# A six-layer local-attention pass: a floor of its own on GpSimd, and another order of the steps' work on all four engines

## The chip, the cores and the metric

The kernel runs on one core of one Trainium2 chip. The metric is device time in microseconds for one launch. The engines are named as in the profile: PE is TensorE (matmul; PEld is its weight load), DVE is VectorE, ACT is ScalarE, POOL is GpSimd, and SP is SyncE, which issues the DMAs.

## What is computed

A row of 2048 tokens of width 128 in fp32 goes through four blocks, each with a residual: softmax attention, a pass of six layers with windowed attention and a gated FFN, linear attention, and the six-layer pass again with the same weights. The change touches only the six-layer pass. One layer of it, cut from the reference (16 heads of 64; a window of 32 that looks one window back; DEPTH is 6):

```python
def l2norm(t):
    return t / jnp.maximum(jnp.linalg.norm(t, axis=-1, keepdims=True), 1e-12)

def attn_layer(x, Wqkv, qs, ksc, Wo):
    q, k, v = jnp.split(x @ Wqkv, 3, -1)
    q = l2norm(q) * qs
    k = l2norm(k) * ksc
    q = q * cos * scale + rotate_half(q) * sin * scale
    k = k * cos * inv + rotate_half(k) * sin * inv
    out = local_attention(q, k, v)
    return out @ Wo

for i in range(DEPTH):
    x = attn_layer(shift_tokens(x), ...) + x
    x = ffn_layer(shift_tokens(x), ...) + x
```

## The kernel before

`block_program` calls `softmax_attention`, `local_stack` (names begin with f), `linear_attention`, `local_stack` again (names begin with g), and `add_stack`. In `local_stack` every engine has a program of its own, written out in order; semaphores tie them together. Each runs a hardware loop over 6 layers, and in a layer (`layer`) it runs 16 tiles of 128 tokens: tiles 0 to 2 written out, tiles 3 to 12 in a hardware loop of two tiles a turn, tiles 13 to 15 written out, then two or three drain tiles between which the FFN's groups (`group`) begin.

A tile has four steps, c = 0 to 3, and n = 4t + c counts them through the layer. Step n starts one half of q or one half of k (512 columns, 8 heads) for tile t and carries older steps on. The pipeline is seven steps deep. In the order in which the work of step n passes:

- **qkv** (PE, L1168): `ps_qk` = x·W, one 512-column matmul. It waits for qh(n-2), which frees its bank.
- **sq** (ACT, L984): the square of it. **ss** (DVE, L1073): sum per head, 8 columns. **rn** (POOL, L928): ss to the power −1/2.
- **qh** (DVE, L1067), a step later: `ps_qk` times rn, with rn held at 1e12 at most. **t1**, **t2** (DVE, L1094, L1096): the two products of the rotation. **qr** (POOL, L933): their sum.
- **qkT** (PE, L1237), two steps later: four transposes of qr. **qT** (ACT, L1013) or **kT** (ACT, L1015 and L1017): its copy.
- **mask** and **scores** (PE, L1195, L1202), four steps later, into the one buffer `ps_s`. **nmx** (DVE, L1078): negative maxima. **exp** (ACT, L1002): four exponentials with sums. `ps_s` is free again behind exp.
- **recip**, **pn** (DVE, L1084, L1087), **pT** (PE, L1173: four transposes; ACT, L988: their copy), **o** (PE, L1221: values), **aT** (ACT, L1024: its copy).
- At c = 0 and 2, **v** (PE, L1185) and its copy **vt** (ACT, L994); at c = 1 the next tile's x is transposed (PE, L1157) and copied (**xT**, ACT, L976), through the same bank as v; at c = 3, **Wo** (PE, L1231: 8 products of 128 columns) of the tile two back; at the next c = 0 but one, **y** (DVE, L1063) adds the residual.

Every engine takes its instructions in the order written. The orders within a step are: PE qkv, pT, x, v, scores, o, Wo, qkT; ACT sq, pT, vt, xT, exp, qT or kT, aT; DVE y, qh, ss, nmx, recip, pn, t1, t2; POOL rn, qr.

Of the kernel before, what the change touches and what calls it, by code (L numbers as in the profile page):

```python
# [624 lines left out]
def local_stack(nc, tag, w, consts, xf, xa):  # L625
# [6 lines left out]
    with ExitStack() as ctx:  # L632
# [100 lines left out]
        pl_rn, dv_qh, dv_t2, pl_qr = (sem("pl_rn", STEPS, 2), sem("dv_qh", STEPS, 2),  # L733
# [231 lines left out]
        def _(act):  # L965
# [12 lines left out]
            def tile(L, t, q):  # L978
                for c in range(4):
                    n, b = 4 * t + c, c % 2  # L980
                    if real(t, c, 0):
# [13 lines left out]
                    if c == 1 and real(t + 1, 0, 0):  # L995
                        put_xT(L, t + 1, 1 - q)
# [54 lines left out]
        def _(dve):  # L1051
# [5 lines left out]
            def tile(L, t, q):  # L1057
                for c in range(4):
# [91 lines left out]
        def _(pe):  # L1150
# [8 lines left out]
            def tile(L, t, q):  # L1159
                known = isinstance(t, int)  # L1160
                for c in range(4):
# [536 lines left out]
```

## Time and profile before

| | |
|---|---|
| median of 3 runs | 5309.43 us (5306.88 to 5309.63) |
| the profiled execution | 5306.88 us, of which span 5304.9 us |
| mean granted PE clock over the span | 0.956 of full |
| one layer, from its first qkv to the next layer's (1670.62 to 2009.79) | 339.17 us |
| its first three tiles | 45.99 us |
| a tile of the hardware loop | 17.28 us |
| a written-out tile behind the loop | 17.03 us |

Times within the trace count from the start of the span. A timeline row gives start, duration, engine, line, operation, output and inputs with their shapes; in brackets stands how long the engine sat idle before it and what released it. An instruction may start a little before the one ahead of it on its engine ends, so what a queue costs is read from start to start. The ends of matmuls are modelled.

### The profile page before, as it was taken

The numbers are of one execution on the slowest core, as the hardware profiler recorded it, in microseconds if no ns is written. First come the engines' busy times: TensorE is split into PE (matmuls) and PEld (weight loads), VectorE is DVE, ScalarE is ACT, GpSimd is POOL, SyncE is SP. The second block draws the span as 40 slices with busy tenths as digits, with TensorE's granted clock in tenths as the row PEclk, the third lists the DMA queues.
The fourth block names the chain that finished last, engine by engine and source line by source line (L and its number), as shares of the span: only waits on it lengthen the run. The fifth ranks groups of instructions, "written<-read, shape, count | busy, mean of one in ns | idle before, by whom it ended". The sixth has DMA issues, their size and how long they took to land. (4 is left out here: it accounts for less than half of the span.)

```text
span 5304.9 us, 148219 instructions
## 1 busy us (share of the span) xinstructions
PE 4683.4 (88%) x45702; PEld 2936.7 (55%) x45796; DVE 4006.0 (76%) x8097; ACT 3640.1 (69%) x11776; POOL 2657.8 (50%) x2108
## 2 busy tenths in 40 slices
PE   5999999698998998989989767989989989899896
PEld 1333332366565665656666544665656656566665
DVE  7888886587786877868778546878868778687785
ACT  1777777586785876858768514867858768587684
POOL 3000000465665656656656404656656566566564
PEclk6999999899999999999999877999999999999998
DMA  0000000222222222222222302222222222222223
GB/s 13 1 2 1 2 1 1 85 58 73 57 59 77 59 71 59 59 77 59 65 66 59 85 5 85 60 75 56 57 78 60 71 61 56 77 60 69 66 54 93
DMA packets 332305, 288.20 MB, mean 54 GB/s; under 512 B 149102, under 2 KB 290964, under 8 KB 329748
## 3 DMA queue, kind: packets, MB, share of 16 engines
q1 hardware_dynamic: 331028, 281.93, 20.6%
q8 instruction: 254, 4.16, 0.3%
q14 instruction: 255, 2.09, 0.1%
q10 hardware_dynamic: 768, 0.02, 0.0%
HBM read 100.42 MB, written 30.41 MB: 25 GB/s over the span
## 5 line engine op out<-in xcount | busy, mean ns | idle before, releaser
L928 POOL TENSOR_TENSOR f_rn<-f_ss,f_minus_half 128x8 f32<-128x8 f32 x384 | 636.9, 1658 | 302.0 <-DVE f_ss L1073 297.1
L928 POOL TENSOR_TENSOR g_rn<-g_ss,g_minus_half 128x8 f32<-128x8 f32 x384 | 636.8, 1658 | 301.2 <-DVE g_ss L1073 296.3
L425 DVE TENSOR_REDUCE a_maxima<-a_max 128x1 f32<-128x512 f32 x1024 | 651.8, 687 | 147.4 <-PE a_max L539 110.4
L1002 ACT ACTIVATE f_ex<-f_bank,f_nmx 128x96 f32<-128x96 f32 x1536 | 502.9, 339 | 226.3 <-DVE f_nmx L1078 226.3
L1002 ACT ACTIVATE g_ex<-g_bank,g_nmx 128x96 f32<-128x96 f32 x1536 | 502.9, 339 | 226.2 <-DVE g_nmx L1078 226.2
L349 ACT ACTIVATE a_pex<-a_scores 128x512 f32<-128x512 f32 x1024 | 531.6, 606 | 159.3 <-PE a_scores L548 158.5
L933 POOL TENSOR_TENSOR g_qr<-g_t 128x512 f32<-128x512 f32 x384 | 488.4, 1272 | 269.6 <-DVE g_t L1096 269.6
L933 POOL TENSOR_TENSOR f_qr<-f_t 128x512 f32<-128x512 f32 x384 | 488.4, 1272 | 268.7 <-DVE f_t L1096 268.7
L1168 PE MATMUL g_bank<-g_wqkv,g_xT 128*128 128x512 f32 x768 | 407.9, 614 | 29.9 <-ACT g_xT L976 24.1
L1168 PE MATMUL f_bank<-f_wqkv,f_xT 128*128 128x512 f32 x768 | 407.0, 612 | 29.9 <-ACT f_xT L976 24.5
L1073 DVE TENSOR_REDUCE f_ss<-f_sq 128x8 f32<-128x512 f32 x384 | 263.5, 686 | 209.7 <-ACT f_sq L984 195.4
L1073 DVE TENSOR_REDUCE g_ss<-g_sq 128x8 f32<-128x512 f32 x384 | 263.5, 686 | 209.0 <-ACT g_sq L984 195.6
L539 PE MATMUL a_max<-a_stackT 128*128 128x512 bf16 x963 | 345.8, 396 | 22.1 <-DVE a_maxima L425 14.0
L280 POOL COPY a_v_head<-a_v_all 128x128 f32 (+1 forms) x16 | 4.6, 290 | 694.2 <-PE a_sums L557 694.2
L548 PE MATMUL a_scores<-a_stackT 128*128 128x512 bf16 x991 | 308.6, 382 | 27.3 <-ACT a_pex L349 20.2
L1002 ACT ACTIVATION_READ_ACCUMULATOR f_ex<-f_bank,f_nmx 128x1 f32 x1536 | 311.4, 203 | 0.0
L1002 ACT ACTIVATION_READ_ACCUMULATOR g_ex<-g_bank,g_nmx 128x1 f32 x1536 | 311.3, 203 | 0.0
L1237 PE MATMUL f_bank<-f_ident,f_qr 128*128 128x128 f32 x1536 | 248.3, 284 | 47.9 <-POOL f_qr L933 47.3
L1237 PE MATMUL g_bank<-g_ident,g_qr 128*128 128x128 f32 x1536 | 248.7, 285 | 47.5 <-POOL g_qr L933 46.3
L1173 PEld LDWEIGHTS f_bank<-f_ident,f_pn 128*96 128x96 f32 x1536 | 173.3, 126 | 206.7 <-DVE f_pn L1087 123.2
L1173 PEld LDWEIGHTS g_bank<-g_ident,g_pn 128*96 128x96 f32 x1536 | 172.9, 126 | 207.0 <-DVE g_pn L1087 122.9
L1067 DVE SCALAR_TENSOR_TENSOR f_qh<-f_rn,f_bank 128x512 f32<-128x512 f32 x384 | 261.5, 681 | 28.8 <-POOL f_rn L928 28.8
(238 smaller groups left out, 12000.6 us busy)
## 6 DMA issues: line engine op xcount, KB each, us to landing
f_vw<-f_vt SPq DMA_DIRECT2D x96, 384.0 KB, 4.2
g_vw<-g_vt SPq DMA_DIRECT2D x96, 384.0 KB, 4.3
f_vw<-f_vt SPq DMA_DIRECT2D x96, 256.0 KB, 3.6
g_vw<-g_vt SPq DMA_DIRECT2D x96, 256.0 KB, 3.6
f_vw<-f_vt SPq DMA_DIRECT2D x96, 128.0 KB, 2.3
g_vw<-g_vt SPq DMA_DIRECT2D x96, 128.0 KB, 2.3
f_wqkv<-in_f_Wqkv_dram SPq DMA_DIRECT2D x7, 1536.0 KB, 9.5
g_wqkv<-in_f_Wqkv_dram SPq DMA_DIRECT2D x7, 1536.0 KB, 9.3
```

The costliest lines, as they stand in the source:

```text
L349: act.activation(pex[:, kt % 2, i % NG, :], ps_s[i % 3][:], ACT.Exp).then_inc(act_ex, 1)
L425: dve.tensor_reduce(maxima[:, m // 4, m % 4:m % 4 + 1], ps_max[m % 3][:], AX.X, ALU.max).then_inc(dv_max, 1)
L539: pe.matmul(ps_max[m % 3][:], stackT[:, slot, 0, P * (m // 4):P * (m // 4) + P], stackT[:, slot, 1, GQ * (m % 4):GQ * (m % 4) + GQ], start ...
L548: pe.matmul(ps_s[i % 3][:], stackT[:, slot, 1, P * kt:P * kt + P], stackT[:, slot, 0, GQ * g:GQ * g + GQ], start=True, stop=True).then_inc ...
L928: pool.tensor_tensor(rn[:, b, :], ss[:, b, :], minus_half[:], ALU.pow).then_inc(pl_rn, 1)
L933: pool.tensor_tensor(qr[:, 1 - b, :], t1[:, 1 - b, :], t2[:, 1 - b, :], ALU.add).then_inc(pl_qr, 1)
L1002: last = act.activation(ex[:, b, u, :], ps_s[:, h, KEYS * jj:KEYS * jj + KEYS], ACT.Exp, bias=nmx[:, b, u:u + 1], accum_out=sm[:, b, u:u + 1])
L1067: dve.scalar_tensor_tensor(out=heads(qh[:, 1 - b, :]), in0=rn[:, 1 - b, :].unsqueeze(2).broadcast_to([P, 8, DH]), scalar=1e12, in1=heads(p ...
L1073: dve.tensor_reduce(ss[:, b, :], heads(sq[:, b, :]), AX.X, ALU.add).then_inc(dv_ssq, 1)
L1168: pe.matmul(ps_qk[b][:], xT[:, q, :], wqkv[:, at:at + 512], start=True, stop=True).then_inc(pe_qkv, 1)
L1173: last = pe.transpose(ps_pT[0:KEYS, P * u:P * u + P], pn[:, b, u, :], ident[:])
L1237: last = pe.transpose(ps_qkT[:, P * j:P * j + P], qr[:, b, P * j:P * j + P], ident[:])
```

## The change

The floor under ss moves: instead of holding rn at 1e12 inside qh on DVE, POOL first takes the larger of ss and 1e-24 into a new tile `sg`, waits for that, and raises sg to −1/2; qh becomes a plain product. Then the order within a step changes on three engines:

- ACT: the copy pT goes ahead of sq, and xT ahead of vt (the two are never in one step).
- DVE: nmx goes ahead of ss.
- PE: scores go ahead of x and v, and at c = 3 Wo goes ahead of o.

The waits move with their instructions and are otherwise unchanged.

```diff
+        sg = sb("sg", [P, 2, 8])
...
@@ POOL
                         pool.wait_ge(dv_ssq, upto(dv_ssq, L, n)).then_inc(own["pool"], 1)
+                        pool.tensor_scalar(sg[:, b, :], ss[:, b, :], 1e-24, None, ALU.max).then_inc(pl_sg, 1)
+                        pool.wait_ge(pl_sg, upto(pl_sg, L, n))
                         pool.wait_ge(dv_qh, upto(dv_qh, L, n - 2))
-                        pool.tensor_tensor(rn[:, b, :], ss[:, b, :], minus_half[:], ALU.pow).then_inc(pl_rn, 1)
+                        pool.tensor_tensor(rn[:, b, :], sg[:, b, :], minus_half[:], ALU.pow).then_inc(pl_rn, 1)
@@ ACT
+                    if real(t, c, 6):
+                        act.wait_ge(pe_pT, upto(pe_pT, L, n - 6))
+                        act.wait_ge(pe_o, upto(pe_o, L, n - 8))
+                        act.copy(pT[0:KEYS, b, :, :], ...).then_inc(act_pT, 1)
                     if real(t, c, 0):
                         act.wait_ge(pe_qkv, upto(pe_qkv, L, n))
                         act.wait_ge(dv_ssq, upto(dv_ssq, L, n - 2))
                         act.activation(sq[:, b, :], ps_qk[b][:], ACT.Square).then_inc(act_sq, 1)
-                    if real(t, c, 6):
-                        act.wait_ge(pe_pT, upto(pe_pT, L, n - 6))
-                        act.wait_ge(pe_o, upto(pe_o, L, n - 8))
-                        act.copy(pT[0:KEYS, b, :, :], ...).then_inc(act_pT, 1)
+                    if c == 1 and real(t + 1, 0, 0):
+                        put_xT(L, t + 1, 1 - q)
                     if c % 2 == 0 and real(t, c, 0):
                         half = c // 2
                         act.wait_ge(pe_v, upto(pe_v, L, 2 * t + half))
                         act.wait_ge(ld_vw[1 - q], upto(ld_vw[1 - q], L, (t - 1) >> 1, 48))
                         act.copy(vt[:, q, 512 * half:512 * half + 512], ps_v[:]).then_inc(act_v, 1)
-                    if c == 1 and real(t + 1, 0, 0):
-                        put_xT(L, t + 1, 1 - q)
@@ DVE
                         dve.wait_ge(pl_rn, upto(pl_rn, L, n - 1))
-                        dve.scalar_tensor_tensor(out=heads(qh[:, 1 - b, :]), in0=rn[:, 1 - b, :].unsqueeze(2).broadcast_to([P, 8, DH]),
-                                                 scalar=1e12, in1=heads(ps_qk[1 - b][:]), op0=ALU.min, op1=ALU.mult).then_inc(dv_qh, 1)
-                    if real(t, c, 0):
-                        dve.wait_ge(act_sq, upto(act_sq, L, n))
-                        dve.wait_ge(pl_rn, upto(pl_rn, L, n - 2))
-                        dve.tensor_reduce(ss[:, b, :], heads(sq[:, b, :]), AX.X, ALU.add).then_inc(dv_ssq, 1)
+                        dve.tensor_tensor(heads(qh[:, 1 - b, :]), heads(ps_qk[1 - b][:]),
+                                          rn[:, 1 - b, :].unsqueeze(2).broadcast_to([P, 8, DH]), ALU.mult).then_inc(dv_qh, 1)
                     if real(t, c, 4):
...
                         dve.tensor_reduce(nmx[:, b, :].rearrange("p (h j) -> p h j", h=2),
...
+                    if real(t, c, 0):
+                        dve.wait_ge(act_sq, upto(act_sq, L, n))
+                        dve.wait_ge(pl_rn, upto(pl_rn, L, n - 2))
+                        dve.tensor_reduce(ss[:, b, :], heads(sq[:, b, :]), AX.X, ALU.add).then_inc(dv_ssq, 1)
@@ PE, after qkv and pT
-                    if c == 1 and real(t + 1, 0, 0):
-                        transpose_x(L, t + 1, 1 - q)
-                    if c % 2 == 0 and real(t, c, 0):
-                        half = c // 2
...
-                        pe.matmul(ps_v[:], xT[:, q, :], wqkv[:, at:at + 512], start=True, stop=True).then_inc(pe_v, 1)
                     if real(t, c, 4):
...
                         last.then_inc(pe_s, 1)
+                    if c == 1 and real(t + 1, 0, 0):
+                        transpose_x(L, t + 1, 1 - q)
+                    if c % 2 == 0 and real(t, c, 0):
+                        half = c // 2
+                        pe.wait_ge(act_v, upto(act_v, L, 2 * t + half - 1))
+                        if not half:
+                            pe.wait_ge(dv_y, upto(dv_y, L, t - 3))
+                        if half and real(t + 1, 0, 0):
+                            pe.wait_ge(act_xT, upto(act_xT, L, t + 1))
+                        at = 2 * INNER + 512 * half
+                        pe.matmul(ps_v[:], xT[:, q, :], wqkv[:, at:at + 512], start=True, stop=True).then_inc(pe_v, 1)
+                    if c == 3 and real(t - 2, 0, 0):
+                        pe.wait_ge(act_aT, upto(act_aT, L, 4 * t - 5))
+                        pe.wait_ge(act_v, upto(act_v, L, min(2 * t, 2 * NT - 2) + 1 if known else 2 * t + 1))
+                        pe.wait_ge(dv_y, upto(dv_y, L, t - 3))
+                        for j in range(PAIRS):
+                            last = pe.matmul(ps_y[:, 0:P], aT[:, q, j, :], wo[:, j, :], start=(j == 0), stop=(j == PAIRS - 1))
+                        last.then_inc(pe_Wo, 1)
                     if real(t, c, 7):
...
                         last.then_inc(pe_o, 1)
-                    if c == 3 and real(t - 2, 0, 0):
...
-                        last.then_inc(pe_Wo, 1)
```

## Rows read from the trace of the kernel before

**Rows 1.** The page, part 1: busy time, share and count of each engine.

```profile
PE 4683.4 (88%) x45702; PEld 2936.7 (55%) x45796; DVE 4006.0 (76%) x8097; ACT 3640.1 (69%) x11776; POOL 2657.8 (50%) x2108
```

**Rows 2.** Stretches: length, busy PE, PEld, DVE, ACT, POOL, clock, DMA, GB/s.

```profile
1785.68:1802.96 17.28, 16.73 (x199) 11.42 (x198) 14.69 (x30) 14.38 (x53) 11.67 (x8) 1.00 0.23 57
1670.62:1716.61 45.99, 38.95 (x344) 22.07 (x344) 35.85 (x67) 30.83 (x108) 33.09 (x22) 0.95 0.28 65
1923.37:1940.40 17.03, 16.64 (x198) 11.24 (x197) 14.77 (x30) 14.25 (x53) 11.68 (x8) 1.00 0.28 63
```

**Rows 3.** Timeline of PE in that loop tile: start, duration, instruction [idle <-releaser].

```profile
1786.98 1.02 PE L1185 MATMUL f_bank<-f_wqkv,f_xT 128*128 128x512 f32 x2
...
1787.84 0.33 PE L1195 MATMUL f_bank<-f_mask_bf,f_ident_bf 128*128 128x192 bf16 x2
...
1788.59 0.69 PE L1221 MATMUL f_bank<-f_pT,f_vw 128*64 128x64 f32 x16
...
1795.58 0.11 PEld L1195 LDWEIGHTS f_bank<-f_mask_bf,f_ident_bf 128*128 128x128 bf16 x2 [0.81 <-ACT f_kT L1017]
...
1800.03 0.69 PE L1221 MATMUL f_bank<-f_pT,f_vw 128*64 128x64 f32 x16
```

**Rows 4.** Timeline of ACT in the same tile.

```profile
1788.22 0.59 ACT L994 COPY f_vt<-f_bank 128x512 f32<-128x512 f32 x1 [0.18 <-PE f_bank L1185]
...
1789.46 0.34 ACT L1002 ACTIVATE f_ex<-f_bank,f_nmx 128x96 f32<-128x96 f32 x1 [0.65 <-DVE f_nmx L1078]
...
1790.74 0.59 ACT L1013 COPY f_qT<-f_bank 128x512 f32<-128x512 f32 x1
...
1791.21 0.40 ACT L1024 COPY f_aT<-f_bank 128x256 f32<-128x256 f32 x1
...
1792.43 0.30 ACT L976 COPY f_xT<-f_bank 128x128 f32<-128x128 f32 x1
...
1793.33 0.34 ACT L1002 ACTIVATE f_ex<-f_bank,f_nmx 128x96 f32<-128x96 f32 x1 [0.60 <-DVE f_nmx L1078]
...
1797.53 0.34 ACT L1002 ACTIVATE f_ex<-f_bank,f_nmx 128x96 f32<-128x96 f32 x1 [0.27 <-DVE f_nmx L1078]
```

**Rows 5.** Timeline of DVE and POOL at c=1 of it.

```profile
1792.14 0.69 DVE L1073 TENSOR_REDUCE f_ss<-f_sq 128x8 f32<-128x512 f32 x1 [0.24 <-ACT f_sq L984]
...
1792.74 0.55 DVE L1078 TENSOR_REDUCE f_nmx<-f_bank 128x4 f32<-128x384 f32 x1
...
1793.12 1.65 POOL L928 TENSOR_TENSOR f_rn<-f_ss,f_minus_half 128x8 f32<-128x8 f32 x1 [0.46 <-DVE f_ss L1073]
...
1794.49 0.69 DVE L1096 TENSOR_TENSOR f_t<-f_qh,f_rope 128x512 f32<-128x512 f32 x1
...
1795.09 0.68 DVE L1067 SCALAR_TENSOR_TENSOR f_qh<-f_rn,f_bank 128x512 f32<-128x512 f32 x1
```

**Rows 6.** Timeline of POOL at a layer's FFN: the pair var, rstd.

```profile
1954.49 0.22 POOL L937 TENSOR_SCALAR f_var<-f_mv 128x2 f32<-128x2 f32 x1 [8.23 <-DVE f_mv L1107]
1954.79 0.71 POOL L939 TENSOR_TENSOR f_rstd<-f_var,f_minus_half 128x2 f32<-128x2 f32 x1
```

**Rows 7.** Timeline of a layer's fill: first of 18 long rn, and others.

```profile
1677.49 1.85 POOL L928 TENSOR_TENSOR f_rn<-f_ss,f_minus_half 128x8 f32<-128x8 f32 x1 [1.56 <-DVE f_ss L1073]
...
1677.76 0.69 DVE L1096 TENSOR_TENSOR f_t<-f_qh,f_rope 128x512 f32<-128x512 f32 x1
...
1679.37 0.69 DVE L1067 SCALAR_TENSOR_TENSOR f_qh<-f_rn,f_bank 128x512 f32<-128x512 f32 x1 [0.92 <-POOL f_rn L928]
...
1684.54 1.02 PE L1168 MATMUL f_bank<-f_wqkv,f_xT 128*128 128x512 f32 x2
...
1687.68 1.65 POOL L928 TENSOR_TENSOR f_rn<-f_ss,f_minus_half 128x8 f32<-128x8 f32 x1 [0.26 <-DVE f_ss L1073]
...
1688.48 0.69 DVE L1096 TENSOR_TENSOR f_t<-f_qh,f_rope 128x512 f32<-128x512 f32 x1
...
1703.28 1.02 PE L1168 MATMUL f_bank<-f_wqkv,f_xT 128*128 128x512 f32 x2
```

More of the change, by code:

```diff
@@ L732, in local_stack @@
         pe_qkv, act_sq, dv_ssq = sem("pe_qkv", STEPS), sem("act_sq", STEPS), sem("dv_ssq", STEPS, 2)
-        pl_rn, dv_qh, dv_t2, pl_qr = (sem("pl_rn", STEPS, 2), sem("dv_qh", STEPS, 2),
+        pl_sg, pl_rn, dv_qh, dv_t2, pl_qr = (sem("pl_sg", STEPS), sem("pl_rn", STEPS, 2), sem("dv_qh", STEPS, 2),
                                              sem("dv_t2", STEPS), sem("pl_qr", STEPS, 2))
@@ L980, in tile @@
                     n, b = 4 * t + c, c % 2
+                    if real(t, c, 6):
+                        act.wait_ge(pe_pT, upto(pe_pT, L, n - 6))
+                        act.wait_ge(pe_o, upto(pe_o, L, n - 8))
+                        act.copy(pT[0:KEYS, b, :, :], ps_pT[0:KEYS, :].rearrange("p (u q) -> p u q", u=4)).then_inc(act_pT, 1)
                     if real(t, c, 0):
@@ L984, in tile @@
                         act.activation(sq[:, b, :], ps_qk[b][:], ACT.Square).then_inc(act_sq, 1)
-                    if real(t, c, 6):
-                        act.wait_ge(pe_pT, upto(pe_pT, L, n - 6))
-                        act.wait_ge(pe_o, upto(pe_o, L, n - 8))
-                        act.copy(pT[0:KEYS, b, :, :], ps_pT[0:KEYS, :].rearrange("p (u q) -> p u q", u=4)).then_inc(act_pT, 1)
+                    if c == 1 and real(t + 1, 0, 0):
+                        put_xT(L, t + 1, 1 - q)
                     if c % 2 == 0 and real(t, c, 0):
@@ L1174, in tile @@
                         last.then_inc(pe_pT, 1)
-                    if c == 1 and real(t + 1, 0, 0):
-                        transpose_x(L, t + 1, 1 - q)
-                    if c % 2 == 0 and real(t, c, 0):
-                        half = c // 2
-                        pe.wait_ge(act_v, upto(act_v, L, 2 * t + half - 1))
-                        if not half:
-                            pe.wait_ge(dv_y, upto(dv_y, L, t - 3))
-                        if half and real(t + 1, 0, 0):
-                            pe.wait_ge(act_xT, upto(act_xT, L, t + 1))
-                        at = 2 * INNER + 512 * half
-                        pe.matmul(ps_v[:], xT[:, q, :], wqkv[:, at:at + 512], start=True, stop=True).then_inc(pe_v, 1)
                     if real(t, c, 4):
@@ L1224, in tile @@
                         last.then_inc(pe_o, 1)
-                    if c == 3 and real(t - 2, 0, 0):
-                        pe.wait_ge(act_aT, upto(act_aT, L, 4 * t - 5))
-                        pe.wait_ge(act_v, upto(act_v, L, min(2 * t, 2 * NT - 2) + 1 if known else 2 * t + 1))
-                        pe.wait_ge(dv_y, upto(dv_y, L, t - 3))
-                        for j in range(PAIRS):
-                            last = pe.matmul(ps_y[:, 0:P], aT[:, q, j, :], wo[:, j, :], start=(j == 0), stop=(j == PAIRS - 1))
-                        last.then_inc(pe_Wo, 1)
                     if real(t, c, 2):
```

## Prediction

> **What bounds the kernel now.** First the page: PE is busy 88% of the span, DVE 76%, ACT 69%, POOL 50% [rows 1]. That is an average over four stages, and the change touches only the two passes through `local_stack` (f and g), 12 layers of 16 tiles of 4 steps. So the second view is a table of stretches. One tile of the hardware loop (10 of 16 tiles in a layer) lasts 17.28 us and PE is busy for 16.73 of it; one of the three written-out tiles behind the loop lasts 17.03 us; the first three tiles of a layer, in which the pipeline fills, last 45.99 us together with PE busy for 38.95 [rows 2]. The first stretch runs from one qkv of c=0 to the next (1785.68 to 1802.96); PE's clock is granted in full there (1.00).
>
> The third view is the order of time in that tile, read engine by engine. I call the start of qkv at c=0 T0, and E0, E1, E2 the starts of the exponentials at c=0, 1, 2: T0+3.78, +7.65, +11.85 [rows 2, 4]. Read back from T0 of the next tile: `o`, Wo and qkT lie without a gap on PE from 1800.03 to 1802.96, 2.93 us; `o` waited for the copy of aT behind E2 (E2 to `o`: 2.50 us; exponentials, qT and aT fill 2.15 of it, 1.75 from 1789.46 to 1791.21 and 0.40) [rows 2 to 4]. E2 waits for nmx, nmx stands behind ss on DVE, ss waits for sq, and sq stands behind exp, the qk copy and aT on ACT: 4.20 us a turn, and 3.87 for E1 [rows 4, 5]. E0 hangs on PE: qkv, pT, v, mask, scores, then nmx [rows 3]. So the tile is PE from `o`(c=3) to scores(c=0), and ACT with DVE between. PE is not busy for 0.55 us of the tile [rows 2], and some of its waits are hidden under matmul ends that are modelled; read from start to start they come to about 1.0 a tile, the most that a better order can give back, 156 us over 156 steady tiles.
>
> **The change, part by part.** *Taken off or exchanged at no cost.* DVE's min with 1e12 goes out of qh. The three-operand form takes 0.68 us, a plain product of 512 columns (t2) 0.69 [rows 5]: worth 0, bounds −0.01 and +0.01.
>
> *Added on POOL.* The floor sg and a wait for it. The trace has this pair at two columns: `var` takes 0.22 us and rstd starts 0.30 after it [rows 6]. So rn starts 0.30 later after ss than before. Lower bound 0.22; upper 0.45, if the wait between them costs more inside the loop, as the nearest rows allow: 0.35 passes between the end of aT and `o` [rows 3, 4], 0.08 between the end of var and rstd [rows 6]. POOL has free time for it (11.67 busy of 17.28 [rows 2]), so only the latency of rn counts, 768 times: 0 where rn is not awaited, 0.30 where it is. The Trainium skill (GPSIMD Engine Reference, § 4.1 Engine selection) speaks against it: an elementwise maximum belongs on VectorE. By that rule the floor inside DVE's instruction is free, as the qh row bears out [rows 5]; without sg the ring below is 3.72, the fill term falls to about 0 and the sum to 5308.
>
> *DVE: nmx ahead of ss.* Nothing is added, but the ring rn → qh → nmx → ss → sg → rn now has nmx in it: 1.65 + 0.03 + 0.60 + 0.46 + 0.69 + 0.29 + 0.30 = 4.02 us a step [rows 5 to 7] (0.03 is from the end of rn at 1679.34 to qh at 1679.37). Before it was 3.26. Four turns and y's 0.2 are 16.3, under 17.28, so it does not bind as such, but it is close.
>
> *PE: scores ahead of v.* mask, the first of scores(c=0), starts at T0+1.30, behind qkv and pT, where it started at 2.16; mask and scores hold PE for 0.75 (1787.84 to 1788.59), so v goes from 1.30 to 2.05 [rows 3]. *ACT: pT before sq, xT before vt, vt before exp as before.* ACT works in order, so exp still stands behind vt, and vt behind v. From v's start to vt is 1.24 us (1786.98 to 1788.22), a copy of 512 columns lets the next ACT instruction in after 0.47 (qT to aT) [rows 3, 4]: E0 = 2.05 + 1.24 + 0.47 = T0+3.76, against 3.78. The 0.86 us that nmx gains there is eaten by vt. The Trainium skill (TensorE: Matmul & The Clock Gate, the table of the engine at its head) says that ScalarE's queue is strictly first in, first out; the trace shows the same, as vt waits 0.18 us for PE with the exponentials queued behind it [rows 4].
>
> E1: on ACT, exp, qT, aT, two copies take 2.97 to xT (1789.46 to 1792.43) and xT 0.27: E1 = T0+7.00 [rows 4]. On DVE, from mask to nmx is 1.02 (1787.84 to 1789.46 less 0.60 from nmx to exp), so nmx T0+2.32, ss 2.78, rn 4.06 to 5.71, qh 5.74, nmx 6.34, exp 6.94. So ACT bounds it, by 0.06. But two unknowns lie on the DVE side: the wait in the loop (0 to 0.15) and rn's own length. rn took 1.65 us nearly always, but 1.85 to 1.93 in the 18 cases of 384 where t2 was done 0.6 to 0.7 us ahead of its normal end (the first: t2 at 1678.45, 1677.49 + 1.65 = 1679.14), and 1.65 again where that was 0.16 (t2 at 1689.17, rn's end at 1689.33) [rows 7]. Now t2 would be done 0.35 ahead (2.58 after the start of ss against 2.93 [rows 5]): lengthening between 0 and 0.27, nearer the 0.16 case. I take 0.23 for both together: E1 = 7.17, bounds 7.00 and 7.36. That is 0.48 better than 7.65.
>
> E2: the gain goes again. mask at c=2 waits for the kT copy, 2.26 after E1 as before, but v is now behind it, no longer covering that wait: E1 + 2.26 + 0.75 + 1.24 + 0.47 = E1+4.72, where it was 4.20 [rows 3, 4]: E2 = 11.89 against 11.85.
>
> *PE: Wo ahead of `o`.* Wo now takes the wait for aT, `o` follows it; 2.50 + 2.93 as before. T0' = 17.32 against 17.28. Over 120 loop tiles +5 us, bounds 17.15 (−16) and 17.51 (+28). In the 36 written-out tiles the same sum starts from shorter releases (17.03 now [rows 2]), I take −0.1 each, −4 us, bounds −9 and +8.
>
> *The fill.* Here rn is awaited at every step and nothing covers sg. In steps 0 to 3 the ring without nmx carries the path: three rn in a row at +0.30, qkv(4) +0.9 us. From step 4 to step 9 qkv starts came 3.75 apart (13.92 and 32.66 after the layer's first) [rows 7]; the new ring allows 4.02 to 4.07, five steps, +1.6. The tile that follows recovers some 0.3 of that through earlier scores. Together +2.2 us a layer, times 12: +26. Bounds: +0.9 (the ring is hidden from step 4 on), 11 us, and +4 (rn at its long 1.92 throughout), 48 us. What is late next is qkv, then all of the layer; nothing later catches up, as the layer ends in the same drain and FFN. The drain has no sq, v or rn; Wo ahead of `o` delays one `o` by 1.9 us, under the wait for FFN's first transposes: 0, bounds 0 and 2 us a layer. SP's queue is not passed by anything; the DMA of vw is issued a tile ahead of its use.
>
> **Sum.** 5306.9 (the profiled execution, span 5304.9, 2.5 under the median of the three) + 5 − 4 + 26 = 5334; against the median, 5336. I say 5335.
>
> **The rivals.** *The ring of POOL and DVE binds everywhere* (slower by far). If rn is 1.92 at each step and the loop wait costs 0.10, the ring is 4.39, four turns and y 17.76 > 17.28: +0.48 × 156 = 75, and some 4.7 a layer in the fill, 56: about 5438. It decides from 4.27 a step on. For it: the rows of 1.85 and more; against: that rn kept 1.65 where t2 was 0.16 ahead [rows 7]. Chance 0.15.
>
> *The steady tile gains more than the fill loses* (faster). Mechanism: the release of vt behind v and of Wo behind aT. In the loop vt starts 0.22 after v's end and `o` 0.35 after aT's [rows 3, 4], but if the new neighbours let them go after 0.1 each, E0, E2 and Wo come 0.1, 0.1 and 0.2 earlier, and with ACT bounding E1 the period is 17.15 − 0.4 = 16.75: −0.53 × 120 = −64, plus 26 and −4: 5265. It decides from a period of 17.08. For it: PE is idle 1.0 a tile, and the written-out tiles are 0.25 shorter with the same work. Chance 0.13.
>
> *The change does not show.* Steady tiles 17.15, the fill half hidden: −16 − 4 + 14 is within 0.2% (11 us, about what a measurement can tell). Chance 0.13.
>
> **How the numbers follow.** My forecast with its own range 5318 to 5385 has 0.59. All cases: 5295 to 5430 leaves out most of the faster rival and the end of the slow one. Slower by over 0.2%: 0.59 + 0.15 = 0.74; within: 0.13; faster: 0.13.
>
> **What would show it.** In a loop tile of the changed kernel: period 17.2 to 17.5; vt at T0+3.3 with PE as its releaser and exp right behind it; E1 near T0+7.1, E2 near 11.9; mask at c=2 waiting 0.3 to 0.4 for kT; sg 0.22 to 0.3 us and rn 0.30 behind it. In the fill, qkv of step 9 some 2.5 us later than 32.7 after the layer's first. Wrong it would be if E0 comes well before 3.7, if rn is 1.9 in steady tiles, or if the fill is no longer than 46.5.

## Result and profile after

The changed kernel takes 5557.01 us (median of 4 runs, 5553.79 to 5559.11) against 5308.16 (4 runs beside it, 5306.01 to 5309.63): ratio 1.0469, 95% interval 1.045 to 1.0487, slower by 249 us. I had said slower, 5335, and 5430 at most.

The page of the changed kernel, part 1, and three groups of its part 5 (the columns are busy us, mean ns of one, idle time before it and what ended that):

```profile
PE 4778.2 (86%) x45702; PEld 2962.8 (53%) x45796; DVE 3995.7 (72%) x8097; ACT 3633.8 (65%) x11776; POOL 3288.9 (59%) x2876
...
L931 POOL TENSOR_TENSOR f_rn<-f_sg,f_minus_half 128x8 f32<-128x8 f32 x384 | 744.8, 1939 | 32.0
L1070 DVE TENSOR_TENSOR f_qh<-f_bank,f_rn 128x512 f32<-128x512 f32 x384 | 265.6, 692 | 370.5 <-POOL f_rn L931 370.5
L928 POOL TENSOR_SCALAR f_sg<-f_ss 128x8 f32<-128x8 f32 x384 | 219.8, 572 | 339.0 <-DVE f_ss L1083 339.0
```

ACT and DVE did as much as before, POOL 631 us more [rows 1]. That is far over 768 floors at 0.22 (169 us): a floor takes 0.57, and rn, which took 1.65 in nearly all cases [rows 5], takes 1.94 on average. DVE's qh now stands 370 us waiting for rn in f alone.

The stretches that answer to [rows 2], one loop tile and the first three tiles of a layer:

```profile
1822.35:1840.70 18.35, 17.21 (x199) 11.51 (x198) 14.61 (x30) 14.32 (x54) 15.06 (x13) 1.00 0.22 54
1714.92:1767.31 52.39, 42.03 (x344) 23.82 (x345) 35.19 (x65) 30.73 (x107) 39.60 (x33) 0.90 0.24 57
```

The tile is 1.07 us longer than 17.28. The fill shown is 6.4 longer than 45.99, but 45.99 was a short one. This is the fill of the layer ahead of it in the kernel before:

```profile
1329.99:1377.85 47.86, 41.08 (x343) 22.98 (x344) 35.94 (x67) 30.88 (x108) 33.14 (x22) 0.89 0.27 63
```

Of the 12 fills of the kernel before, five took 45.98 to 46.30 us with the clock at 0.94 or 0.95, and seven took 47.57 to 48.03 with it at 0.88 or 0.89. After, they take 52.39 to 52.83. The means are 47.13 and 52.59, so a fill is 5.5 longer. Over the 12 layers of both traces the fills are 65 us longer, the 120 loop tiles 130, and the written-out tiles behind them, up to the last qkv, 51. That is 246 of the 252 us between the two spans.

The timeline of DVE, ACT and POOL in that tile, from nmx at c=0 to the next turn (it answers to [rows 4, 5]):

```profile
1825.22 0.55 DVE L1076 TENSOR_REDUCE f_nmx<-f_bank 128x4 f32<-128x384 f32 x1
...
1825.68 0.68 DVE L1083 TENSOR_REDUCE f_ss<-f_sq 128x8 f32<-128x512 f32 x1
...
1826.48 0.56 DVE L1090 TENSOR_TENSOR f_pn<-f_ex,f_rd 128x384 f32<-128x384 f32 x1
...
1826.55 0.58 POOL L928 TENSOR_SCALAR f_sg<-f_ss 128x8 f32<-128x8 f32 x1 [0.74 <-DVE f_ss L1083]
...
1826.95 0.68 DVE L1097 TENSOR_TENSOR f_t<-f_qh,f_rope 128x512 f32<-128x512 f32 x1
...
1827.22 1.94 POOL L931 TENSOR_TENSOR f_rn<-f_sg,f_minus_half 128x8 f32<-128x8 f32 x1
...
1829.20 0.69 DVE L1070 TENSOR_TENSOR f_qh<-f_bank,f_rn 128x512 f32<-128x512 f32 x1 [0.95 <-POOL f_rn L931]
...
1829.81 0.55 DVE L1076 TENSOR_REDUCE f_nmx<-f_bank 128x4 f32<-128x384 f32 x1
...
1830.27 0.68 DVE L1083 TENSOR_REDUCE f_ss<-f_sq 128x8 f32<-128x512 f32 x1
...
1830.39 0.34 ACT L1005 ACTIVATE f_ex<-f_bank,f_nmx 128x96 f32<-128x96 f32 x1 [0.92 <-DVE f_nmx L1076]
```

From ss to ss is 4.59 us: ss to sg 0.87, sg to rn 0.67, rn to qh 1.98, qh to nmx 0.61, nmx to ss 0.46. All four turns of the tile look like this one, and 4 times 4.59 is 18.36, the tile. The ring that the prediction drew binds at every step; it is just 0.57 longer than its 4.02. The prediction had named "rn is 1.9 in steady tiles" as a sign that it was wrong, and that is what came.

### The profile page after: what moved, and what is told of

It is laid out like the page before. It is cut to its first block and busy times, and to the rows that moved or that the text cites. A ratio compares the mean times of both kernels' runs of the same rounds, so it can differ in the third digit from the quotient of the medians.

```text
span 5557.1 us, 149601 instructions
## 1 busy us (share of the span) xinstructions
PE 4778.2 (86%) x45702; PEld 2962.8 (53%) x45796; DVE 3995.7 (72%) x8097; ACT 3633.8 (65%) x11776; POOL 3288.9 (59%) x2876
## 5 line engine op out<-in xcount | busy, mean ns | idle before, releaser
L931 POOL TENSOR_TENSOR g_rn<-g_sg,g_minus_half 128x8 f32<-128x8 f32 x384 | 744.8, 1940 | 32.0
L931 POOL TENSOR_TENSOR f_rn<-f_sg,f_minus_half 128x8 f32<-128x8 f32 x384 | 744.8, 1939 | 32.0
L1070 DVE TENSOR_TENSOR f_qh<-f_bank,f_rn 128x512 f32<-128x512 f32 x384 | 265.6, 692 | 370.5 <-POOL f_rn L931 370.5
L1070 DVE TENSOR_TENSOR g_qh<-g_bank,g_rn 128x512 f32<-128x512 f32 x384 | 265.6, 692 | 370.5 <-POOL g_rn L931 370.5
L928 POOL TENSOR_SCALAR f_sg<-f_ss 128x8 f32<-128x8 f32 x384 | 219.8, 572 | 339.0 <-DVE f_ss L1083 339.0
L928 POOL TENSOR_SCALAR g_sg<-g_ss 128x8 f32<-128x8 f32 x384 | 219.8, 572 | 337.4 <-DVE g_ss L1083 337.4
```

Of the source, the lines that this page charges most:

```text
L928: pool.tensor_scalar(sg[:, b, :], ss[:, b, :], 1e-24, None, ALU.max).then_inc(pl_sg, 1)
L931: pool.tensor_tensor(rn[:, b, :], sg[:, b, :], minus_half[:], ALU.pow).then_inc(pl_rn, 1)
L1070: dve.tensor_tensor(heads(qh[:, 1 - b, :]), heads(ps_qk[1 - b][:]), rn[:, 1 - b, :].unsqueeze(2).broadcast_to([P, 8, DH]), ALU.mult).then_ ...
```

## The experiments

Twelve kernels ran. The change has three separable parts: the floor sg on POOL; DVE's order (nmx ahead of ss); the orders of PE and ACT. With the kernel before and the changed one, six of the runs give all their combinations (median us; in brackets the difference that the floor makes). The kernel before was run again beside each batch, with medians of 5305.86 to 5308.72, so differences between rows are good to a few us:

```
DVE's order  PE, ACT order   floor in qh    floor sg on POOL
old          old             5307 (before)  5337  (+29)
old          new             5552           5578  (+26)
new          old             5366           5692  (+326)
new          new             5336           5557  (+221)
```

**The floor alone**, with all orders as before:

```diff
-                        pool.tensor_tensor(rn[:, b, :], ss[:, b, :], minus_half[:], ALU.pow).then_inc(pl_rn, 1)
+                        pool.tensor_scalar(sg[:, b, :], ss[:, b, :], 1e-24, None, ALU.max).then_inc(pl_sg, 1)
+                        pool.wait_ge(pl_sg, upto(pl_sg, L, n))
+                        pool.tensor_tensor(rn[:, b, :], sg[:, b, :], minus_half[:], ALU.pow).then_inc(pl_rn, 1)
```

> The kernel before with only the floor moved to POOL (sg and its wait; qh a plain product), all orders as before. Port theory (a POOL instruction that starts while DVE runs a product of two SBUF tensors waits for the end of it): in a loop tile sg starts under nmx, which reads PSUM, and takes 0.24 us; rn starts 0.33 later and keeps some 1.65 us; qh had 0.3 us to spare, so the tile stays within 0.1 us of 17.28. In the fill, where the products t1 and t2 run right behind ss, sg takes 0.5 and rn 1.9, and a layer loses 2 to 3 us: about 5340 us (5325 to 5360). Rival (the floor costs 0.58 and rn behind a floor 1.94 of themselves, wherever they stand): qh waits at every step, the tile is over 18 us, 5450 us or more. Rival (the orders on PE and ACT cost the time): near 5308 to 5340 too.

5336.59 us, ratio 1.0055 (1.0038 to 1.0072). The loop tile stayed at 17.27; the first three tiles of a layer went from 47.13 to 48.80 on the mean of 12, and that is where 20 of the 29 us lie. Timeline of DVE and POOL in a steady step of it:

```profile
1790.32 0.69 DVE L1076 TENSOR_REDUCE f_ss<-f_sq 128x8 f32<-128x512 f32 x1 [0.23 <-ACT f_sq L987]
1790.92 0.55 DVE L1081 TENSOR_REDUCE f_nmx<-f_bank 128x4 f32<-128x384 f32 x1
1791.20 0.24 POOL L928 TENSOR_SCALAR f_sg<-f_ss 128x8 f32<-128x8 f32 x1 [0.37 <-DVE f_ss L1076]
...
1791.52 1.67 POOL L931 TENSOR_TENSOR f_rn<-f_sg,f_minus_half 128x8 f32<-128x8 f32 x1
1791.59 0.56 DVE L1090 TENSOR_TENSOR f_pn<-f_ex,f_rd 128x384 f32<-128x384 f32 x1
```

Here sg is 0.24 and rn starts 0.32 after it: the pair costs what the prediction said. The floor itself is not what costs 221.

**All the orders without the floor** (the changed kernel with the min left in DVE's qh and no sg):

```diff
-                        pool.tensor_scalar(sg[:, b, :], ss[:, b, :], 1e-24, None, ALU.max).then_inc(pl_sg, 1)
-                        pool.wait_ge(pl_sg, upto(pl_sg, L, n))
-                        pool.tensor_tensor(rn[:, b, :], sg[:, b, :], minus_half[:], ALU.pow).then_inc(pl_rn, 1)
+                        pool.tensor_tensor(rn[:, b, :], ss[:, b, :], minus_half[:], ALU.pow).then_inc(pl_rn, 1)
```

> The changed kernel with the floor put back into DVE's qh instruction: new orders on PE, ACT and DVE, no sg. Port theory: rn starts 0.87 us behind the start of ss, early in pn, and takes 1.95 to 2.0; the ring rn, qh, nmx, ss is 4.0 us a step, 16 a tile, and does not bind; the tile is 17.1 to 17.3 us as the prediction worked out for ACT, the time 5280 to 5325 us. Rival (the orders on PE and ACT cost the time): 5500 us or more. Rival (costs of POOL's own, no contention): rn 1.65 us, time 5270 to 5310.

5335.79 us, ratio 1.0054 (1.0038 to 1.0071), loop tile 17.35. Timeline of a steady step:

```profile
1795.71 0.56 DVE L1087 TENSOR_TENSOR f_pn<-f_ex,f_rd 128x384 f32<-128x384 f32 x1
1795.77 2.00 POOL L928 TENSOR_TENSOR f_rn<-f_ss,f_minus_half 128x8 f32<-128x8 f32 x1 [0.72 <-DVE f_ss L1080]
1796.19 0.69 DVE L1094 TENSOR_TENSOR f_t<-f_qh,f_rope 128x512 f32<-128x512 f32 x1
...
1796.80 0.68 DVE L1096 TENSOR_TENSOR f_t<-f_qh,f_rope 128x512 f32<-128x512 f32 x1
```

rn is long, 2.00, with no sg ahead of it, so the pair is not what makes it long. Nor is t2: it is done at 1797.48, no earlier than rn's normal end (1795.77 + 1.65 = 1797.42), where my reading of [rows 7] wanted 1.65. But rn starts just inside pn. The ring is 3.97 here (rn starts at 1791.80 and 1795.77), four turns 15.9, and doesn't bind. The time was a miss all the same, 11 us over the 5325 at most that I had expected. I had not counted that the new order gives PE itself more work: it is busy for 17.14 us of a tile where it was 16.73 [rows 2].

**The floor with DVE's order, and the changed kernel with DVE's old order.** Each moves one block:

```diff
+                    if real(t, c, 0):
+                        dve.wait_ge(act_sq, upto(act_sq, L, n))
+                        dve.wait_ge(pl_rn, upto(pl_rn, L, n - 2))
+                        dve.tensor_reduce(ss[:, b, :], heads(sq[:, b, :]), AX.X, ALU.add).then_inc(dv_ssq, 1)
                     if real(t, c, 4):
                         ...
-                    if real(t, c, 0):
-                        dve.wait_ge(act_sq, upto(act_sq, L, n))
-                        dve.wait_ge(pl_rn, upto(pl_rn, L, n - 2))
-                        dve.tensor_reduce(ss[:, b, :], heads(sq[:, b, :]), AX.X, ALU.add).then_inc(dv_ssq, 1)
```

(the second of them; the first has sg and the opposite move on the kernel before).

> The kernel before with sg on POOL and nmx ahead of ss on DVE; PE and ACT as before. Port theory: the ring of 4.59 us a step binds as in the changed kernel, tile 18.35 to 18.45 us, 5540 to 5570 us. Rival (the orders on PE and ACT cost the time): 5310 to 5350 us.

> The changed kernel with DVE's old order (ss ahead of nmx); sg on POOL and the new orders on PE and ACT stay. Port theory: sg starts under nmx (PSUM) and takes 0.24, rn about 1.65 to 1.7, the ring is 3.6 us a step: 5310 to 5350 us. Rival (the floor costs 0.58 and rn 1.94 of themselves): ring 4.2 us, sg and rn as long as in the changed kernel, 5400 us or more. Rival (orders on PE and ACT): 5500 us or more.

5691.83, ratio 1.0726 (1.0708 to 1.0744), and 5578.22, ratio 1.0513 (1.0495 to 1.0531). Both are misses, by 122 and 228 us. The first has the same ring of 4.59 and on top a step of 5.3 at c=0, where nmx also waits for scores that stand behind v: tile 19.05. The second has a tile of 18.54; its time is the one that I had given to the rival of the orders on PE and ACT. It puts the lengths back but not the time. Its timeline of a steady step:

```profile
1819.98 0.69 DVE L1076 TENSOR_REDUCE f_ss<-f_sq 128x8 f32<-128x512 f32 x1 [0.69 <-ACT f_sq L991]
1820.58 0.55 DVE L1081 TENSOR_REDUCE f_nmx<-f_bank 128x4 f32<-128x384 f32 x1
1820.86 0.24 POOL L928 TENSOR_SCALAR f_sg<-f_ss 128x8 f32<-128x8 f32 x1 [0.83 <-DVE f_ss L1076]
...
1821.18 1.67 POOL L931 TENSOR_TENSOR f_rn<-f_sg,f_minus_half 128x8 f32<-128x8 f32 x1
1821.25 0.56 DVE L1090 TENSOR_TENSOR f_pn<-f_ex,f_rd 128x384 f32<-128x384 f32 x1
```

With ss ahead of nmx the floor starts while DVE reads PSUM (nmx), and rn while DVE has nothing but the end of a small reciprocal. Both are short, although pn begins 0.07 us into rn. In this kernel 353 of f's 384 rn start under that reciprocal; all take 1.66 or 1.67 us, and pn keeps its own 0.56. What DVE runs when rn starts decides, not what it runs later. Yet the kernel is slower than the changed one; that loss is another (below).

**The dispute by itself.** A probe that leaves out all of the model's work: POOL repeats a max of 8 columns, a pow of 8 and an add of 512, while DVE does, phase by phase, nothing, or one kind of instruction back to back.

```diff
+                    pool.tensor_scalar(small[k][:], a[:, 0:8], 1e-24, None, ALU.max).then_inc(pl, 1)
+                    pool.tensor_tensor(power[k][:], small[k][:], half[:], ALU.pow).then_inc(pl, 1)
+                    last = pool.tensor_tensor(wide[k][:], a[:], b[:], ALU.add)
...
+                    if kind == "two_sbuf":
+                        dve.tensor_tensor(d[:], a[:], b[:], ALU.mult).then_inc(dv, 1)
+                    elif kind == "psum_sbuf":
+                        dve.tensor_tensor(d[:], ps[:], b[:], ALU.mult).then_inc(dv, 1)
+                    elif kind == "reduce":
+                        dve.tensor_reduce(d[:, 0:8], a[:].rearrange("p (h d) -> p h d", h=8), AX.X, ALU.add).then_inc(dv, 1)
```

> The disputed cost by itself: none of the model's work, POOL repeats a floor of 8 columns, a power of 8 columns and a sum of 512 columns, each behind a wait for the one ahead, while DVE is idle or repeats one kind of instruction: product of two SBUF tensors (512 or 384 columns), product of a PSUM and an SBUF tensor, reduction of an SBUF tensor, one-input scaling of an SBUF tensor. Port theory: idle, PSUM product and reduction: floor 0.22 to 0.25 us, power 1.65; beside the product of two SBUF tensors the floor takes 0.25 to 0.8 (mean near 0.5) and the power 1.65 to 2.2. Rival (lengths of POOL's own): the same in all phases.

Timeline of POOL with DVE idle, and then groups of the probe for pow against three kinds of DVE instruction (each group: busy us, mean ns; the last name says the phase):

```profile
16.41 0.24 POOL L135 TENSOR_SCALAR small_idle<-a 128x8 f32<-128x8 f32 x1
16.74 1.67 POOL L138 TENSOR_TENSOR power_idle<-small_idle,half 128x8 f32<-128x8 f32 x1
18.48 1.26 POOL L141 TENSOR_TENSOR wide_idle<-a,b 128x512 f32<-128x512 f32 x1
```

```profile
L138 POOL TENSOR_TENSOR power_one_sbuf<-small_one_sbuf,half 128x8 f32<-128x8 f32 x8 | 14.9, 1866 | 0.7
...
L138 POOL TENSOR_TENSOR power_psum_sbuf<-small_psum_sbuf,half 128x8 f32<-128x8 f32 x8 | 13.3, 1666 | 0.7
L138 POOL TENSOR_TENSOR power_reduce<-small_reduce,half 128x8 f32<-128x8 f32 x8 | 13.3, 1665 | 0.7
```

A DVE product with one input in PSUM, or a reduction of one SBUF tile, costs POOL nothing: 1666 and 1665 ns as with DVE idle. Under DVE products of two SBUF tiles, timeline of POOL and DVE:

```profile
41.23 1.33 POOL L141 TENSOR_TENSOR wide_two_sbuf<-a,b 128x512 f32<-128x512 f32 x1
...
41.37 1.75 DVE L161 TENSOR_TENSOR dve_two_sbuf<-a,b 128x512 f32<-128x512 f32 x1
...
42.65 0.56 POOL L135 TENSOR_SCALAR small_two_sbuf<-a 128x8 f32<-128x8 f32 x1
43.29 1.94 POOL L138 TENSOR_TENSOR power_two_sbuf<-small_two_sbuf,half 128x8 f32<-128x8 f32 x1
```

0.24 becomes 0.56 and 1.67 becomes 1.94, the two lengths of the changed kernel (0.58, 1.94), with nothing of the kernel around them. Read from start to start, which doesn't hang on where the profile puts an end, the max costs 0.64 in place of 0.33 and the pow 2.02 in place of 1.74. DVE can lose as well: the product that starts 0.14 us into POOL's add of 512 columns takes 1.75 us, where the others take 0.68. The Trainium skill (GPSIMD Engine Reference, § 1 Specifications) says that the engine shares its SBUF interfaces with VectorE, and names as contention DVE instructions with two SBUF inputs or in a two-port performance mode. The probe agrees in kind: two SBUF inputs cost, PSUM with SBUF doesn't, and a one-input multiplication from SBUF to SBUF does too (pow 1866 ns on the mean), while a one-input reduction doesn't.

**DVE's order alone**, and **PE's and ACT's alone**, with the floor left in qh:

```diff
@@ the one kernel, DVE
-                    if real(t, c, 0):
-                        ... (ss)
                     if real(t, c, 4):
                         ... (nmx)
+                    if real(t, c, 0):
+                        ... (ss)
@@ the other, ACT
-                    if real(t, c, 0):
-                        ... (sq)
                     if real(t, c, 6):
                         ... (pT)
+                    if real(t, c, 0):
+                        ... (sq)
+                    if c == 1 and real(t + 1, 0, 0):
+                        put_xT(L, t + 1, 1 - q)
@@ the other, PE
-                    if c % 2 == 0 and real(t, c, 0):
-                        ... (v)
                     if real(t, c, 4):
                         ... (mask, scores)
+                    if c % 2 == 0 and real(t, c, 0):
+                        ... (v)
+                    if c == 3 and real(t - 2, 0, 0):
+                        ... (Wo)
                     if real(t, c, 7):
                         ... (o)
```

> The kernel before with only nmx put ahead of ss. Port theory: rn starts in pn and takes 1.95 to 2.0; with scores still behind v, ss at c=0 waits for nmx, and qh at c=1 comes some 0.4 us later than before; the tile is 17.3 to 17.6 us, 5310 to 5370 us. Rival (a power's length is its own): rn 1.65, 5300 to 5320 us.

> The kernel before with only the new orders on PE and ACT. Port theory: rn as before (1.65 in the loop). sq comes 0.5 us later behind pT, E0 stays bound by v and vt at T0+3.76, ss and rn later; tile 17.2 to 17.6 us, 5300 to 5360 us. Rival (these orders cost the time): 5500 us or more.

5365.61, ratio 1.0114 (1.0097 to 1.0131), tile 17.50; and 5552.28, ratio 1.0461 (1.0444 to 1.0479), tile 18.54. The first lies in the expected range, the second is a miss: I had 5300 to 5360, and the rival's "5500 or more" came. It shows why the orders belong together. Its timeline of ACT and DVE at one step:

```profile
1819.35 0.58 ACT L984 COPY f_pT<-f_bank 96x512 f32<-96x512 f32 x1 [0.21 <-PE f_bank L1173]
1819.83 0.60 ACT L988 ACTIVATE f_sq<-f_bank 128x512 f32<-128x512 f32 x1
1820.46 0.69 DVE L1073 TENSOR_REDUCE f_ss<-f_sq 128x8 f32<-128x512 f32 x1 [1.40 <-ACT f_sq L988]
1821.06 0.55 DVE L1078 TENSOR_REDUCE f_nmx<-f_bank 128x4 f32<-128x384 f32 x1
```

sq now stands 0.48 behind pT, ss waits for sq (1.40 us of DVE), and nmx, on which all exponentials hang, stands behind ss. So two of the four turns are longer by pT: from E0 to E1 4.32 us in place of 3.87, from E1 to E2 4.67 in place of 4.20. In f, rn is 1.65 in all but the 18 cases in the fills that were long before too.

**vt behind the exponentials**, on top of all orders without the floor, because the prediction had vt holding the exponentials back:

```diff
@@ ACT
-                    if c % 2 == 0 and real(t, c, 0):
-                        ... (vt)
                     if real(t, c, 4):
                         ... (exp)
+                    if c % 2 == 0 and real(t, c, 0):
+                        ... (vt)
```

> The orders without the floor on POOL (as e2), and on ACT vt behind exp, so that the exponentials do not stand behind v. By the reading of the prediction (exp at c=0 and c=2 waits for vt, vt for v): E0 goes from T0+3.76 to about 3.1 and E2 comes 0.5 earlier, the tile falls towards 16.7 us, bounded by the ring of 4.0 a step (16.2 with y) or PE's 16.3: 5210 to 5260 us. Rival (vt behind exp makes the next v or the x transpose wait, which share its bank): no gain, 5300 us or more.

5329.71, ratio 1.0042 (1.0025 to 1.0059), against 1.0054 without it: the intervals overlap. E0 came at T0+2.92 and E2 at T0+10.95, but the tile stayed at 17.30, and the 5210 to 5260 that I had expected was a miss. The rival had the number but not the reason, as neither v nor the x transpose waits in this tile:

```profile
1794.75:1812.05 17.30, 17.14 (x199) 11.50 (x198) 14.81 (x30) 14.67 (x53) 12.76 (x9) 1.00 0.23 56
```

PE is busy for 17.14 of the 17.30 us. With early exponentials PE's own queue is the bound, and the new order has made it longer: in this order the instruction behind v starts 1.06 after it, the one behind Wo 1.98 and the one behind x 0.26, where it was 0.86, 1.89 and 0.11 before.

**The changed kernel without the suspected contention.** pn, t1 and t2 are replaced by reductions of one tile and about the same length (so these three products are left out of the computation); every order, wait and POOL instruction stays.

```diff
-                        dve.tensor_tensor(pn[:, 1 - b, :, :], ex[:, 1 - b, :, :],
-                                          rd[:, 1 - b, :].unsqueeze(2).broadcast_to([P, 4, KEYS]), ALU.mult).then_inc(dv_pn, 1)
+                        dve.tensor_reduce(pn[:, 1 - b, :, 0], ex[:, 1 - b, :, :], AX.X, ALU.add).then_inc(dv_pn, 1)
...
+                        dve.tensor_reduce(t1[:, 1 - b, 0:8], heads(qh[:, 1 - b, :]), AX.X, ALU.add)
+                        dve.tensor_reduce(t2[:, 1 - b, 0:8], heads(qh[:, 1 - b, :]), AX.X, ALU.add).then_inc(dv_t2, 1)
```

> The changed kernel whole, but VectorE's pn, t1 and t2 are no longer products of two SBUF tiles: a reduction of about their length with one input stands in each place (those products are left out of the computation). My theory: GpSimd's sg and rn are long because they start while VectorE runs such a product and wait for its end. Then sg falls from 0.58 to about 0.24 us, rn from 1.94 to about 1.65, a turn of rn, qh, nmx, ss, sg from 4.59 to about 3.95, which no longer binds; a loop tile takes about 17.3 us and the kernel 5310 to 5345. Rival: the lengths are GpSimd's own when its two operations stand back to back, whatever VectorE does: sg 0.58, rn 1.94, a tile of 18.35 and about 5557 as in the changed kernel.

5336.85 us, ratio 1.0052 (1.0035 to 1.0069). Two groups of its page and the timeline of a steady step:

```profile
L931 POOL TENSOR_TENSOR f_rn<-f_sg,f_minus_half 128x8 f32<-128x8 f32 x384 | 639.8, 1666 | 32.2 <-POOL f_sg L928 0.3
...
L928 POOL TENSOR_SCALAR f_sg<-f_ss 128x8 f32<-128x8 f32 x384 | 92.4, 241 | 452.5 <-DVE f_ss L1083 452.5
```

```profile
1820.95 0.56 DVE L1090 TENSOR_REDUCE f_pn<-f_ex 128x4 f32<-128x384 f32 x1
...
1821.03 0.24 POOL L928 TENSOR_SCALAR f_sg<-f_ss 128x8 f32<-128x8 f32 x1 [0.74 <-DVE f_ss L1083]
...
1821.36 1.67 POOL L931 TENSOR_TENSOR f_rn<-f_sg,f_minus_half 128x8 f32<-128x8 f32 x1
```

sg starts at the same place as in the changed kernel, 0.08 into pn, and is short. The ring is 3.97 (sg at 1821.03 and again at 1825.00), the tile 17.34, the first three tiles 48.20 on the mean of 12. This settles it: with all parts of the change in place, 220 of the 249 us (5557.01 less 5336.85) are POOL's two instructions contending with DVE's products of two SBUF tiles.

**ACT's order alone, and PE's order alone** (the two halves of the kernel at 5552):

```diff
@@ ACT, the one kernel
-                    if real(t, c, 0):
-                        ... (sq)
                     if real(t, c, 6):
                         ... (pT)
+                    if real(t, c, 0):
+                        ... (sq)
@@ PE, the other
-                    if c % 2 == 0 and real(t, c, 0):
-                        ... (v)
                     if real(t, c, 4):
                         ... (mask, scores)
+                    if c % 2 == 0 and real(t, c, 0):
+                        ... (v)
```

(each with all the moves of its engine in the kernel of both).

> Before with the new order on ScalarE alone. My theory for the 5552 of the PE and ACT orders together: with ss still ahead of nmx, each turn exp, qk copy, aT, pT, sq, ss, nmx, exp is longer by the transposes and copy that now stand ahead of sq (about 0.3 to 0.5 us a step), so this part alone gives a loop tile of 18.2 to 18.6 us and 5500 to 5560. Rival: it is TensorE's order that costs, and this kernel stays at about 5308.

> Before with the new order on TensorE alone. My theory: the small matmuls of o take 0.1 to 0.2 us longer behind v, x and Wo than behind a mask, some 0.5 to 0.7 us of TensorE's own time a tile, but the scores come no earlier where VectorE and ScalarE aren't ready for them; a loop tile of 17.2 to 17.8 us and 5300 to 5400. Rival: TensorE's order is what costs in the run of both orders, with 5500 or more here.

5498.71, ratio 1.0353 (1.0335 to 1.0371), tile 18.33: as expected, just under the band. 5459.01, ratio 1.0284 (1.0267 to 1.0301), tile 18.04: a miss, I had 5300 to 5400. I had counted only PE's own time. Timeline of PE and ACT around c=2 in it:

```profile
1813.44 0.34 PE L1184 MATMUL f_bank<-f_mask_bf,f_ident_bf 128*128 128x192 bf16 x2 [0.89 <-ACT f_kT L1017]
...
1814.20 1.12 PE L1204 MATMUL f_bank<-f_wqkv,f_xT 128*128 128x512 f32 x2
...
1815.36 0.58 ACT L994 COPY f_vt<-f_bank 128x512 f32<-128x512 f32 x1 [0.74 <-PE f_bank L1204]
...
1815.84 0.35 ACT L1002 ACTIVATE f_ex<-f_bank,f_nmx 128x96 f32<-128x96 f32 x1
```

PE stands 0.89 before mask (v used to fill that gap), v comes behind the scores, and vt, with the exponentials queued behind it, waits 0.74 for v. That is the E2 term of the prediction, shown by itself.

**A version that beats both.** The tile hangs on turns from exp to exp through ACT; in two of four turns the copy of aT can stand behind sq:

```diff
@@ ACT, steps c = 1 and 2 (aT of the step before)
                         act.activation(sq[:, b, :], ps_qk[b][:], ACT.Square).then_inc(act_sq, 1)
+                    if c in (1, 2):
+                        put_aT(L, t, q, c - 1)
...
-                    if real(t, c, 7):
-                        ... (aT)
+                    if c >= 2:
+                        put_aT(L, t, q, c)
```

> Before, with ScalarE's aT of steps 0 and 1 moved behind sq of the next step, so that sq, ss, nmx and the next exponential come earlier by one copy (0.26 us) in two turns of a tile. My theory: these turns set the tile, which falls from 17.27 to about 16.8 us, and the kernel to 5230 to 5270. Rival: o waits for the later aT, TensorE gives the same time back, and the kernel stays within 0.3% of 5308.

5221.78 us (5216.28 to 5224.84), ratio 0.9837 (0.982 to 0.9853): faster than before by 87 us, and 8 us below the range that I had expected. It has none of the change's parts. One of its tiles as a stretch (the columns of [rows 2]), and the only price, `o` waiting for aT:

```profile
1787.31:1804.04 16.73, 16.42 (x201) 11.63 (x205) 14.67 (x30) 14.35 (x54) 11.67 (x8) 1.00 0.24 58
```

```profile
1807.50 0.40 ACT L985 COPY f_aT<-f_bank 128x256 f32<-128x256 f32 x1
...
1808.05 0.69 PE L1227 MATMUL f_bank<-f_pT,f_vw 128*64 128x64 f32 x16 [0.31 <-ACT f_aT L985]
```

## Why the prediction was wrong

The sign was right and the size out of its range: 5295 to 5430 was the range, and even the number of its own slow rival, 5438, lay outside it. Step by step:

*The step that failed* is the sentence on DVE's order: "1.65 + 0.03 + 0.60 + 0.46 + 0.69 + 0.29 + 0.30 = 4.02 us a step ... so it does not bind". Two of its terms were mis-sized. rn's 1.65 is 1.94, and the floor's 0.30 from sg to rn is 0.67; the 0.98 from ss to sg is 0.87. Together 4.59, four turns 18.36 against the 17.28 of before. The ring was drawn right; the durations were taken from rows in which POOL starts under another DVE instruction.

*Why the durations were wrong.* Moving nmx ahead of ss moves the moment at which POOL starts. Before, rn started under nmx, which reads PSUM, and was short. After, sg starts 0.07 us into pn and rn 0.27 into t1, both products of two SBUF tiles. The rows fit one simple sum: own length plus the time to the end of DVE's product, less some 0.14. sg: pn ends at 1827.04, 0.24 + 0.49 − 0.14 = 0.59, measured 0.58. rn: t1 ends at 1827.63, 1.67 + 0.41 − 0.14 = 1.94, as measured. The sum holds within 0.02 us for all 756 sg and rn of f in the changed kernel that start under such a product; the other 12 start with DVE idle and have their own length. That POOL's work waits for the product's end is my reading of this sum, and it doesn't cover all: in the probe a max that started at 71.50 under one product was held until behind the next (71.86 to 72.54) and took 1.15 us. That the contention makes the length is shown, by the probe and by the kernel without the products.

*The clue was in [rows 7].* I tied the 18 long rn to how early t2 was done. The rows allow the other reading. The rn at 1677.49 starts 0.27 us ahead of t2, so inside t1, which runs from 1677.16 to 1677.84. By the same sum it takes 1.65 + 0.35 − 0.15 = 1.85, as it does there. All of the 18 long rn start inside t1, and none of the other 366 starts under a product of two SBUF tiles. The rn at 1687.68 starts 0.8 ahead of t2, before t1 can have begun, and is short. With that reading sg and rn could have been placed under pn and t1 beforehand, and the sum would have been 5306.9 + 168 and a longer fill.

*The rival "ring binds everywhere"* was the mechanism that came; it had 0.15 and 5438. It took rn as 1.92, close to 1.94, but for the step from sg to rn 0.30 plus 0.10, which is 0.67, and so had 4.39 instead of 4.59. It decided from 4.27 on, as its own sum said; the 0.2 for y that it added to four turns didn't come.

*The pair on POOL* was right where nothing contends: 0.24 and 0.32, and the floor costs 29 and 26 us with DVE's old order. I gave its upper bound as 0.45, from waits alone; it had no term for contention on the engine's own duration.

*The fill* was +26 us and the written-out tiles −4, and both were off by more than a reader of the total would think. In the kernel without the products, where nothing contends, the 12 fills are 13 us longer than before, the loop tiles 8 (I had 5), and the written-out tiles, up to the last qkv, 13 where I had −4. With the floor alone the fills are 20 us longer, with contention in them: there sg is 0.50 in 18 of f's 384 cases. In the changed kernel they are 65 longer.

*The chain of ACT and PE.* I had E0 = T0+3.76, E1 = 7.17, E2 = 11.89 and a period of 17.32. Where the ring doesn't bind, the periods are 17.34 (without the products) and 17.35 (without the floor). The kernel without the products takes 5336.85 against my 5335, and that this is so near is luck: the misses in the fill and in the written-out tiles cancel. The kernel without the floor shows it, as there the prediction had 5308, and it took 5335.79. In a tile without the products, T0 is 1809.19 and the exponentials start at 1813.04, 1816.17 and 1820.85: T0+3.85, +6.98, +11.66. E1 and E2 came 0.2 early and PE gave it back. I had put the new order's price on PE at nothing, and PE's own work grew: mask came 0.86 after v before (1786.98 to 1787.84 in [rows 3]), `o` now comes 1.06 after v (1824.40 to 1825.46 in the changed kernel), and in the kernel with vt behind the exponentials PE's own queue is what holds the tile. In the changed kernel itself E0 was T0+3.86, and E1 T0+8.04, with nmx as its releaser: the ring again.

*The faster rival* had the wrong place. What vt's release could bring was tried, and changed nothing that can be told. What did bring time was ACT's aT, which stood in the prediction only as a part of the 2.50 from E2 to `o`.

## What to carry to other kernels

When an order changes, the durations of instructions on POOL are not constants: look at what DVE runs at the moment at which the POOL instruction will start in the new order, and price it again if that has two inputs in SBUF. An agreement of totals is no check of the terms; add them up stage by stage over every layer, and don't take one layer's fill for all. Two spellings of one row (1.65 and 1.85) are a clue to be explained with every row around it, not averaged. Parts of an order that are bad alone (+190 us for ACT's, +150 for PE's, +60 for DVE's) can cost only 29 us together, so measure all corners before crediting one part.

## What the runs showed of the hardware

- POOL with DVE on products of two SBUF tiles: a max of 8 columns 0.56 us for 0.24, a pow of 8 columns 1.94 for 1.67, an add of 512 columns 1.33 for 1.26. The long instruction loses no more than the short one, which fits a wait at the start. DVE waits for POOL's long one: a product of 0.68 takes 1.75 behind the start of the add. It doesn't wait for the pow of 8 columns (pn stays at 0.56).
- It can be far worse. With 56 products of 384 columns back to back on DVE, a POOL add that began 1.15 us into them ended only after they did, 26.33 us later (timeline of the probe):

```profile
139.14 26.35 DVE L167 TENSOR_TENSOR dve_two_sbuf<-a,b 128x384 f32<-128x384 f32 x56
140.29 26.33 POOL L141 TENSOR_TENSOR wide_two_sbuf<-a,b 128x512 f32<-128x512 f32 x1
```

- One and the same fill comes in two lengths in the kernel before. With PE's granted clock at 0.95 of its upper level (2.4 GHz) on the mean, PE is busy for 38.95 of 45.99 us; with 0.89, for 41.08 of 47.86. After, the clock in the fills is 0.88 to 0.94, no lower than that, so no run shows that the change itself slowed matmuls there.
